# Three weight buffers, experts ordered by tile count and an earlier dispatch in an attention and mixture-of-experts kernel

### What is the reference?

```
# x [4, 1024, 1024], ctx [4, 1024, 512], f32; 8 experts, HIDDEN 704, top 2
q, k = ctx @ Wq.T + bq, ctx @ Wk.T + bk             # 128 wide
x = x + softmax(q @ k.T, -1) contracted with layernorm(x)
xt = layernorm(x).reshape(4096, 1024)
scores = sigmoid(xt @ gate_w.T)
_, sel = top_k(scores + expert_bias, 2)
order = argsort(sel.reshape(-1), stable=True)       # tokens by expert
routed_in = xt[order // 2] * top_scores.reshape(-1)[order][:, None]
h = silu(ragged_dot(routed_in, w1t, group_sizes))   # bf16
routed_out = ragged_dot(h * ragged_dot(routed_in, w3t, group_sizes), w2t, group_sizes)
shared = silu(xt @ sw1.T) * (xt @ sw3.T) @ sw2.T    # f32
x = x + shared.at[order // 2].add(routed_out)
```

### What does the change do?

Expert weights get three buffers (`EBUF`), placed apart in one array, and the place of a tile's buffer comes from the plan's table, as an offset in the weights' address. The plan sorts experts by tile count, largest first (`order`, `ends` and the table follow that order), and has 37 steps instead of 21; it is made at the end of the hidden stage's block 6 instead of in block 7. Loads are issued one expert at a time, up and down part together where the buffer is free; the first goes to the buffer where block 6's input lay, the second and third wait for the second routed tile. The last block's four tiles are dispatched one pass (one pair) earlier, and the first gathers are issued one pass earlier. The results `y` are stored from ScalarE's queue. The last stage's first hidden units come one tile at a time (`h0`, at tile 40), and its first residual rows and the next blocks when the routed stage has ended.

```diff
+EBUF = 3
...
-        self.d_wup, self.d_wdn, self.g_w = ring("d_wup", 2), ring("d_wdn", 2), one("g_w")
+        self.d_wup, self.d_wdn, self.g_w = ring("d_wup", EBUF), ring("d_wdn", EBUF), one("g_w")
...
-        self.we_up = [at(f"we_up{p}", [P, DC, 2 * HID], BF16, a0 + p * 2 * (up + down)) for p in (0, 1)]
-        both = at("we", [P, 2, up + down], BF16, a0)
-        self.we_u = both[:, :, 0:up].rearrange("p e (c n) -> p e c n", n=2 * HID)
-        self.we_d = both[:, :, up:up + down].rearrange("p e (c n) -> p e c n", n=D)
+        apart = (q - a0) // 2
+        every = at("we", [P, 2 * (apart // 2) + up + down + 16], BF16, a0)
+        bufs = [every[:, k * (apart // 2):k * (apart // 2) + up + down] for k in range(EBUF)]
+        self.w_up = [t[:, 0:up].rearrange("p (c n) -> p c n", n=2 * HID) for t in bufs]
+        self.w_down = [t[:, up:up + down].rearrange("p (c n) -> p c n", n=D) for t in bufs]
+        self.we = every
+        self.apart = apart // 2
...
-                dispatched[b, j + 2 if b == 0 else j // 2 if b == NB - 1 else j] += (JT * b + j,)
+                at = (b, j + 2) if b == 0 else (b, j) if b < NB - 1 else (b - 1, ITEMS - 1) if j < 2 else (b, 0)
+                dispatched[at] += (JT * b + j,)
+        def units(t):
+            if t < JT:
+                return m.h0[t % 3][:]
+            return m.hb[t // JT % 2][:, :, (t % JT) * P:(t % JT + 1) * P]
...
-                    if b == NB - 1 and p == 2:
+                    if b == NB - 1 and p == 0:
+                        eng.wait_ge(s.v_plan, PLAN_ROWS)
+                        for e in range(E):
+                            row = eng.value_load(m.rows_i[0:1, 1, e:e + 1], min_val=e * REG, max_val=e * REG + TOK)
+                            eng.dma_start(rows_d[bass.ds(row, P), :], m.zeros[:]).then_inc(s.d_tail, 16)
+                    if b == NB - 1 and p == 1:
                         first_rows()
                     store_h(n)
-                    if b == NB - 1:
-                        if p == 0:
-                            eng.wait_ge(s.v_plan, PLAN_ROWS)
-                            for e in range(E):
-                                row = eng.value_load(m.rows_i[0:1, 1, e:e + 1], min_val=e * REG,
-                                                     max_val=e * REG + TOK)
-                                eng.dma_start(rows_d[bass.ds(row, P), :], m.zeros[:]).then_inc(s.d_tail, 16)
-            def store_y(t):
-                eng.wait_ge(s.a_y, t + 1)
-                eng.wait_ge(s.v_y, t + 1)
-                eng.dma_start(y_d[t * P:(t + 1) * P, :], m.y[t % 2][:]).then_inc(s.d_y[t % 2], 16)
+            def load_h0(t):
+                if t >= 3:
+                    eng.wait_ge(s.v_hl, 2 * (t - 2))
+                eng.dma_start(m.h0[t % 3][:], h_d[0][:, :, t * P:(t + 1) * P]).then_inc(s.d_h0[t % 3], 16)
             for t in range(ET):
                 if t + GD < ET:
                     load_g(t + GD)
-                if t >= 1:
-                    store_y(t - 1)
                 if t == 3:
+                    for k in range(3):
+                        eng.wait_ge(s.d_h[k], stored(NB * ITEMS - 3 + k))
                     for c in range(HC):
                         eng.dma_start(m.wd_raw[:, c], sw2[c]).then_inc(s.d_wd, 16)
-                if t == 30:
+                if t == 40:
                     eng.wait_ge(s.v_wd, HC + 1)
-                    for b in (0, 1):
-                        for k in range(3):
-                            eng.wait_ge(s.d_h[k], stored(NB * ITEMS - 3 + k))
-                        eng.dma_start(m.hb[b][:], h_d[b]).then_inc(s.d_hb[b], 16)
-                    for n in (0, 1):
-                        eng.dma_start(m.xd[n][:], x1_d[n]).then_inc(s.d_xd[n], 16)
-            store_y(ET - 1)
+                    for n in range(3):
+                        load_h0(n)
...
+            load_h0(3)
+            for t in range(4):
                 load_xd(t)
+            load_hb(1)
+            load_hb(2)
...
-            def load_up(e):
+            def load_up(k, e):
+                buf = (k + 2) % EBUF
                 for cs in (slice(0, DC // 2), slice(DC // 2, DC)):
-                    eng.dma_start(m.we_u[:, e % 2, cs, :], w13[e][:, cs, :]).then_inc(s.d_wup[e % 2], 16)
-            def load_down(e):
-                eng.dma_start(m.we_d[:, e % 2], w2[e]).then_inc(s.d_wdn[e % 2], 16)
+                    eng.dma_start(m.w_up[buf][:, cs, :],
+                                  w13[bass.ds(e, 1)][:, :, cs, :].rearrange("o p c n -> p (o c) n")).then_inc(
+                                      s.d_wup[buf], 16)
+            def load_down(k, e):
+                buf = (k + 2) % EBUF
+                eng.dma_start(m.w_down[buf], w2[bass.ds(e, 1)].rearrange("o p c n -> p (o c) n")).then_inc(
+                    s.d_wdn[buf], 16)
+            def expert_of(k):
+                return eng.value_load(m.order[0:1, k:k + 1], min_val=0, max_val=E - 1)
...
+            def loaded(k):
+                eng.wait_ge(s.d_wup[(k + 2) % EBUF], 32 * (k // EBUF + 1))
+                eng.sem_inc(s.g_w, 1)
+                eng.wait_ge(s.d_wdn[(k + 2) % EBUF], 16 * (k // EBUF + 1))
+                eng.sem_inc(s.g_w, 1)
+            for p in (0, 1):
+                eng.memset(m.rh[p][:, HID:HC * P], 0.0).then_inc(s.c_pad, 1)
             for t in range(GD):
                 eng.wait_ge(s.d_g[t], 16)
-            eng.wait_ge(s.p_up, ITEMS * (NB - 1) + 2)
-            load_up(0)
-            eng.wait_ge(s.p_up, ITEMS * (NB - 1) + 3)
-            load_down(0)
-            eng.wait_ge(s.p_up, ITEMS * (NB - 1) + 5)
-            load_up(1)
-            load_down(1)
-            for p in (0, 1):
-                eng.memset(m.rh[p][:, HID:HC * P], 0.0).then_inc(s.c_pad, 1)
             eng.wait_ge(s.v_plan, PLAN)
-            for e in range(E):
-                if e >= 2:
-                    last = eng.value_load(m.ends[0:1, e - 2:e - 1], min_val=1, max_val=ET)
+            eng.wait_ge(s.p_up, ITEMS * (NB - 1))
+            for k in range(E):
+                if k >= EBUF:
+                    last = eng.value_load(m.ends[0:1, k - EBUF:k - EBUF + 1], min_val=1, max_val=ET)
+                e = expert_of(k)
+                if k >= EBUF:
                     eng.wait_ge(s.p_ru, last)
                     eng.sem_inc(s.g_turn, 1)
-                    load_up(e)
+                elif k >= 1:
+                    eng.wait_ge(s.p_ru, 2)
+                load_up(k, e)
+                if k >= EBUF:
                     eng.wait_ge(s.p_dn, last)
                     eng.sem_inc(s.g_turn, 1)
-                    load_down(e)
-                eng.wait_ge(s.d_wup[e % 2], 32 * (e // 2 + 1))
-                eng.sem_inc(s.g_w, 1)
-                eng.wait_ge(s.d_wdn[e % 2], 16 * (e // 2 + 1))
-                eng.sem_inc(s.g_w, 1)
+                load_down(k, e)
+                loaded(k)
...
+            def store_y(t):
+                eng.wait_ge(s.a_y, t + 1)
+                eng.wait_ge(s.v_y, t + 1)
+                eng.dma_start(y_d[t * P:(t + 1) * P, :], m.y[t % 2][:]).then_inc(s.d_y[t % 2], 16)
...
+                    store_y(t - 1)
                 if 10 <= t < 10 + HC:
                     wd_high(t - 10)
                 if 60 <= t < 63:
                     hidden_high(t - 60)
             y_left(ET - 1)
+            store_y(ET - 1)
...
+                mark(eng.scalar_tensor_tensor(m.key[:], m.tiles[:], float(E), m.index8[:], ALU.mult, ALU.subtract))
+                mark(eng.tensor_tensor(m.larger[:], m.key[:].unsqueeze(1).broadcast_to([P, E, E]),
+                                       m.key[:].unsqueeze(2).broadcast_to([P, E, E]), ALU.is_gt))
+                mark(eng.tensor_reduce(m.rank9[:, 0:E], m.larger[:], AX, ALU.add))
+                mark(eng.tensor_tensor(m.part8[:], m.larger[:], m.tiles[:].unsqueeze(1).broadcast_to([P, E, E]),
+                                       ALU.mult))
+                mark(eng.tensor_reduce(m.first[:, 0:E], m.part8[:], AX, ALU.add))
+                mark(eng.tensor_tensor(m.until[:, 0:E], m.first[:, 0:E], m.tiles[:], ALU.add))
+                mark(eng.tensor_reduce(m.first[:, E:E + 1], m.tiles[:], AX, ALU.add))
+                mark(eng.tensor_scalar(m.until[:, E:E + 1], m.first[:, E:E + 1], 0.0, float(ET), ALU.mult, ALU.add))
+                mark(eng.tensor_scalar(m.rank9[:, E:E + 1], m.first[:, E:E + 1], 0.0, float(E - 1),
+                                       ALU.mult, ALU.add))
+                mark(eng.scalar_tensor_tensor(m.move[:], m.first[:], -float(P), m.base[:], ALU.mult, ALU.add))
...
-                        plan()
...
+                    if b == NB - 2 and p == 5:
+                        plan()
...
-                expert = eng.value_load(m.table[0:1, 1, t:t + 1], min_val=0, max_val=E - 1)
-                return expert & 1, expert * 2 + 1, expert * 2 + 2
-            def routed_up(t, buf, up_loaded):
```

(141 more changed lines are left out.)

### Where does the old version spend its time?

How to read it: one execution, slowest core, us unless ns; L and a number is a source line. 1 busy time by engine, 2 the same in 40 slices (tenths; PEclk the granted TensorE clock), 3 DMA queues, 4 the chain that set the end, 5 groups by cost and what they waited for, 6 DMA issues and landing times.

```text
span 1882.9 us, 25728 instructions
## 1 busy us (share of the span) xinstructions
PE 1818.2 (97%) x8763; PEld 1316.1 (70%) x8823; DVE 783.1 (42%) x1346; ACT 539.3 (29%) x742; POOL 198.5 (11%) x310
## 2 busy tenths in 40 slices
PE   8799999999999999999999799999999969999999
PEld 6588888888877778777878455555555535688887
DVE  5666666657633222222222123333222213366665
ACT  5544444444424333232322012211111112111110
POOL 0001111011101110110111000000000000122221
PEclk9899999999999999999999899999999979999999
DMA  6436554547635343334325962658249682377673
GB/s 236 169 122 204 179 159 161 165 147 233 212 108 165 122 149 112 111 130 140 112 90 174 214 166 68 145 125 219 73 109 189 146 179 57 98 255 273 247 262 145
DMA packets 195622, 299.82 MB, mean 159 GB/s; under 512 B 86064, under 2 KB 125104, under 8 KB 191408
## 3 DMA queue, kind: packets, MB, share of 16 engines
q1 hardware_dynamic: 180368, 223.72, 37.8%
q0 software_dynamic: 15136, 74.46, 15.1%
HBM read 207.69 MB, written 107.48 MB: 167 GB/s over the span
## 4 chain that ended last, share of the span: by engine, by line
PE 91%; DMA 3%; issue 2%; DVE 1%; ACT 1%; SPq 1%; POOL 0%; POOLq 0%; ACTq 0%; DVEq 0%
PE ps_a L1424 13%; PE ps_c L1495 12%; PE ps_b L1424 10%; PE ps_b L1507 9%; PE ps_a L1362 9%; PE ps_b L1362 9%; PE ps_a L1546 7%; PE ps_c L1546 7%; PE ps_a L1495 6%; PE ps_d L1336 3%; DMA we<-in_w 3%; PE ps_c L1330 2%; PE ps_d L1519 1%; PE ps_a L1304 1%; PE ps_c L1437 1%
## 5 line engine op out<-in xcount | busy, mean ns | idle before, releaser
L1495 PE MATMUL ps_c<-we,rt_gt 128*128 x1123 | 309.2, 356 | 32.6 <-POOLq L664 29.6
L1424 PE MATMUL ps_a<-xt,wu 128*128 128x512 f32 x1152 | 266.1, 390 | 0.0
L1424 PEld LDWEIGHTS ps_a<-xt,wu 128*128 128x128 f32 x1152 | 215.6, 188 | 44.7
L1424 PE MATMUL ps_b<-xt,wu 128*128 128x512 f32 x960 | 224.1, 392 | 0.0
L1495 PE MATMUL ps_a<-we,rt_gt 128*128 x545 | 208.8, 383 | 0.0
L1424 PEld LDWEIGHTS ps_b<-xt,wu 128*128 128x128 f32 x960 | 180.7, 189 | 38.3
L1495 PEld LDWEIGHTS ps_c<-we,rt_gt 128*128 128x128 bf16 x1136 | 111.9, 99 | 125.9 <-issue 35.8
L1507 PE MATMUL ps_b<-we,rt_ht 128*128 x828 | 194.2, 379 | 2.3 <-DVE rt_ht L1219 1.1
L862 ACT ACTIVATE rl_sil<-ps_c 128x192 f32<-128x192 f32 (+1 forms) x142 | 58.1, 461 | 339.0 <-PE ps_a L1495 339.0
L1228 DVE TENSOR_TENSOR rt_rh<-rl_sil,ps_c 128x192 bf16<-128x192 f32 x71 | 25.1, 354 | 310.2 <-ACT rl_sil L862 310.2
L1507 PEld LDWEIGHTS ps_b<-we,rt_ht 128*128 128x128 bf16 x852 | 83.4, 98 | 97.8 <-issue 1.9
(11 more groups left out here) (190 smaller groups left out, 2457.7 us busy)
## 6 DMA issues: line engine op xcount, KB each, us to landing
we<-in_w POOLq DMA_DIRECT2D x16, 1408.0 KB, 16.4
y_d<-rl_y SPq DMA_DIRECT2D x71, 256.0 KB, 2.2
rows_xraw<-in_xt SPq DMA_DIRECT2D x32, 512.0 KB, 4.6
rows_xr<-in_x SPq DMA_DIRECT2D x32, 512.0 KB, 3.6
x_d<-rows_xr SPq DMA_DIRECT2D x32, 512.0 KB, 3.5
xt_d<-rows_x2t SPq DMA_DIRECT2D x32, 512.0 KB, 3.6
hid_xo<-x_d SPq DMA_DIRECT2D x32, 512.0 KB, 4.8
last_st<-xt_d SPq DMA_DIRECT2D x56, 256.0 KB, 4.0
```

Of the source, the lines that this page charges most:

```text
L1424: ins = eng.matmul(bank[:, i], m.wu[k][:, hw, c, :], xb[:, hx, c, :], start=first and c == 0, stop=last and c == DC - 1)
L1495: ins = eng.matmul(to, m.gt[t % GR][:, c, :], m.we_u[:, buf, c, first:first + cols], start=c == 0, stop=c == DC - 1)
```

### How fast was the old version?

| | |
|---|---|
| median of 3 runs | 1884.4 us |
| profiled execution, its span | 1884.62 us, 1882.9 us |
| TensorE busy | 1818.2 us, 97% |
| VectorE, ScalarE, GpSimd busy | 783.1, 539.3, 198.5 us |
| granted TensorE clock, mean | 0.987 |
| chain that ended last | PE 91%, DMA 3%, issue 2% |
| expert weights, half of the up part (1,408 KB) | 16 loads, 16.4 us to landing |

### Did it help?

The edit saved 1.2% of the run time.

The changed kernel took 1860.11 us (median of 4 runs, 1856.94 to 1862.57) against 1884.1 us before (also 4 runs). The ratio is 0.9875, with a 95% interval of 0.9863 to 0.9887: faster by 1.25%, where 1850 us (0.982) was forecast with a range from 1845 to 1859.

The account below looks back on a forecast made before the run. TensorE was taken to bound the kernel nearly everywhere. Waits of 29.6 us plus 2.8 and 3 us of lower clock sum to 35.4 us, to 1849.0; with 1 us allowed for late loads, 1850 us, range 1845 to 1859.

Parts of the forecast that it names:

- The second wait of 18.0 us goes: Routed stage, after an expert of few tiles: three buffers and smallest experts last give loads 60 us against 17 needed.
- The first wait of 11.6 us goes whole: Ahead of the first routed tile: up weights, loaded alone and earlier, land near 1040 us, before TensorE needs them at 1046.4.
- The lower clock costs 5.8 us in all: Matmuls after each routed-stage wait run at 1.2 instead of 2.4 GHz: about 2.8 us lost after one, about 3 at the front.
- The last stage's late loads cost 1 us: Start of last stage: about 5.6 MB loads in 17 to 21 us, needed after about 20; 1 us allowed.
- Stores from ScalarE's queue cost nothing: Stores issued from ScalarE's queue add no time, since ScalarE idles.
- The strongest way to slower, a cost for each computed weight address: 2,556 routed matmuls: 17 ns more on each costs 43 us, ending at about 1892 us; slower given 0.03.

### Why was the prediction right in its direction and wrong by 10 us?

The main cause of the gain is that TensorE no longer stands for expert weights. It waited 29.6 us for them before and 2.1 us after, and the routed stage, with the lower clock that followed the waits, shrank from 585.4 to 554.5 us. The gain on the whole is smaller, 24 us, because the change moved loads to the start of the last stage, where they made a new wait: that stage grew from 251.1 to 259.4 us. With those loads held back until the first gathers had landed, and nothing else changed, it took 251.1 us again and the kernel 1852.34. Of the 10 us that the forecast missed, this is 7.3, as it had allowed 1 for the 8.3; the rest is 2.1 us left of the first wait and about 2.5 us of clock that didn't come back, less the 1.6 us ahead of the routed stage.

1. *The second wait of 18.0 us goes: right.* The forecast gave the credit to three buffers and the order by size together. The runs show that each alone is enough: with three buffers and the experts in numbered order the kernel took 1857.99 us; with the order by size and loads as late as two buffers allow, 1860.64 us. With neither (numbered order, and loads as late as two buffers allow) ten runs took 1881.54 to 1912.76 us, and the profiled one showed a wait of 39.3 us for the last expert's weights.

2. *The first wait of 11.6 us goes whole: nearly.* 2.1 us stayed. The forecast put the gathers' end near 1026 us and the up weights near 1040, and gave as the reason for the old load's 16.87 us that two experts' loads shared the engines. The weights were issued at 1028.46, when TensorE had done with the buffer, and landed at 1046.4: the load of one expert alone took 17.36 us on the chain, no less than before. Holding the expert's down part back did not help either: the wait was then 2.9 us. What sets the 17 us stays open. The whole of the 9.5 us that were saved comes from the earlier issue, 16.3 us ahead of the end of the hidden stage instead of 6.5; how this divides between the earlier dispatch, the earlier gathers and the buffer that was free sooner was not tried.

3. *The lower clock costs 5.8 us in all: over by about 2.5.* The routed stage gave 30.8 us, of which 27.5 are waits, so by difference about 3.3 us came from the clock. For the front the forecast took 3 us and named a row, a clock of 0.84 over 10 us, which gives 1.6; only with the 2 us on either side of that row does one come to about 3. And at the front a stretch at the low clock is left: behind the first tile's own pause for VectorE (1.6 us) 13 matmuls in 4.1 us ran at a clock of 0.61, an estimated 1.6 us lost. Whether that pause or the wait of 2.1 us ahead of the tile brings it is not shown: with the late loads held back the wait was 1.0 us, the pause was the same, and the clock stayed at 1.00.

4. *The last stage's late loads cost 1 us: this is the step that failed; the term measured 8.3 us.* The sum asked when the 5.6 MB would be in place, 17 to 21 us, and compared this with the need for the last of them, at about 20. It left out what else was on the DMA engines then. TensorE can work for two tiles, 15.4 us, before it needs the first sum, since the third tile takes the first one's bank, and this sum hangs on the last store of the results and on GpSimd's gather of them. With all loads issued at once the gathers began 5.8 us after the last routed matmul instead of 3.2, the first sum's inputs came 16.3 us after it instead of 8.2 (4.9 and 9.9 us with the late loads held back, and no wait), and TensorE waited 5.9 us and lost 2.4 more at half clock on the next tile (10.13 us instead of 7.71). Of the Trainium skill, the page "DMA: Bandwidth & Descriptors", section "Issuing engines are not separate DMA queues", says that DMAs of ScalarE, SyncE and GpSimd run on the same 16 engines and interleave. The trace agrees: a gather landed in 9.6 us in the median while SyncE's queue moved 5.12 MB in 17 us, and in 3.7 us in the kernel before, where it moved 1.81 MB in 16.

5. *Stores from ScalarE's queue cost nothing: right, but far too little.* They keep about half of the gain of 24 us. With the stores back on SyncE's queue the kernel took 1871.65 us, 11.5 more, though the wait in the last stage fell to 1.7 us: behind transposing gathers whose issue held the queue for 12.82 and 25.12 us, a store came late and TensorE stood for 16.5 us. The Trainium skill goes on, in the same section of "DMA: Bandwidth & Descriptors", that issuing from several engines saves only issue time, which is usually small beside the DMA. It was the issue time here, but it was not small.

6. *The strongest way to slower, a cost for each computed weight address: did not come.* The matmuls of the up part took 353 and 380 ns in the mean (into `ps_c` and `ps_a`) against 356 and 383 before, those of the down part 379 in both.

### What carries over to other kernels?

When a change frees or moves buffers, list what will be issued at the same moment, and ask of each transfer already on the critical path how much slower it gets beside the new ones, not only when the new ones will land. A store that gates a buffer should not stand in a queue behind transfers whose issue can block. And when two remedies for one wait are made together, each may be enough alone; here a third buffer or an order by size did the same work.

### What did the runs show of the hardware that was not expected?

- With the results stored from SyncE's queue again, the issue of one transposing gather held that queue for 25.12 us, and of another for 12.82, while weights loaded at a DMA share of 1.04 and 241 GB/s. Elsewhere in the same trace such an issue took 1.25. The kernel before shows it too, 19.79 us at 1064.75 us while weights loaded, and no wait of TensorE came of it there. What it waits for, the profile does not name.
- With experts in numbered order and loads two places ahead, the last expert's up part took 36.49 us on the chain, where it took 16.11 us at the same point of the kernel before. Its halves landed in 27.3 us in the median, those of the load ahead of it in 13.9. The engines then moved 132 GB/s with nothing computing. The runs' spread of 31 us suggests that this varies; its cause stays open.
- Which of the first routed tiles ran at the lower clock differed between three of the kernels: the second (clock 0.61) after a wait of 2.08 us, in the changed kernel; the first (clock 0.62) after one of 2.94, with the first expert's down part held back; and none after one of 1.04 us, with the late loads held back, though the pause of 1.6 us within the first tile was there in all three.
